# A decoder kernel of two layers on eight cores: a strand of its own for the gating work, expert buffers four deep, a second staging buffer, ScalarE's silu for the second tile's experts, and a new order of all steps

## The chip, the cores and the metric

The chip is one Trainium2. The kernel runs on all 8 of its cores, each with one batch element of 256 tokens and width 128, and the cores exchange nothing. The metric is device microseconds (us) of the slowest core. Engines are named PE (TensorE's matrix products), PEld (its weight loads), DVE (VectorE), ACT (ScalarE), POOL (GpSimd) and SP (the queue that issues the DMAs).

## The reference

All arithmetic is fp32. Six blocks follow each other, and each ends in a residual sum and a layer norm without scale:

```
x = norm(x + linear_attention(x))        # 64 heads of 64, relu(q), relu(k); heads attend to heads of one token
x = norm(x + cross_attention(x, ctx))    # 16 heads of 8, softmax
x = norm(x + experts(x))                 # 8 experts of 256, relu, top 2
x = norm(x + delta_net(x))               # W_in, two convolutions of 4 taps, silu, gated delta rule, gated norm
x = norm(x + prefix_attention(ctx, x))   # elu + 1, cumulative sums over tokens
x = norm(x + experts2(x))                # 8 experts and 2 shared ones
    h1 = x @ W1 + b1; h3 = x @ W3 + b3; y = silu(h1 * h3) @ W2 + b2
```

In delta_net, x @ W_in has two halves. The first, convolved and through silu, gives q, k, v, the gates and g = xs @ W_g. The second, z, is convolved, goes through silu and enters only the last product with W_out. g enters as silu(g), a factor on the normed output of the delta rule.

## The kernel before

The 256 tokens are two tiles of 128 (t = 0, 1). Every part of the work is a strand, a Python generator for each engine that yields after each named step, and the string ORDER, written out by hand at line 127, says in which order the strands' steps are issued. The same order holds on every engine. So each engine has one instruction stream, and the only freedom is how long it waits on semaphores. The strands are F (q, k, v projections), X (context keys, values, prefix sums), G0 and G1 (attention of heads to heads), W0 and W1 (product with Wo), C0 and C1 (cross attention and first experts), D (projections of the delta net for both tiles), K (fillers), S0 and S1 (delta rule: masks, then six levels of a block inversion, then u, o, state), T0 and T1 (gated norm, output, prefix attention, second experts).

PSUM has 8 banks, two tensors of four named back (bb) and front (fb). In G, a group of heads is drained either by DVE straight from PSUM, or, for groups 1 and 3 (STAGED, line 101), by ACT into a staging buffer (g_act, L442), from which DVE takes the norms (L457, L458) and POOL makes the product (g_pool, L469). There is one staging buffer, in f_h, so the second staged copy waits for POOL's product of the first. The DVE norms of group i write rnorm's half i % 2, and wait for POOL's product of group i - 2.

A filler step ("keep", k_pe, L941) issues 3 matmuls of the identity with itself, of 128x128, which the trace shows as 6 MATMUL rows; nobody reads the result. There are 18 such steps: 4 of the 8 of PREP lie in D, the rest of them at the start of S, and 10 in the T0 strand's stretch before its experts.

In D, line 919 makes the first half of x @ W_in and line 920 the second. The first half's convolution is 4 DVE instructions (L1132, then L1135 three times). The convolution of z is the same 4 instructions reading PSUM bank fb[2], and it stands, with the silu of g (L1160), in DVE's step S0.kk, between the masks (L1150 to L1154) and the first level (L1170, L1172). Its tanh and that of g are ACT's in S0.kk and S1.kk, with the load of the exp and tanh table (L1069) ahead; the silu of z is in DVE's step S1.kk (L1163), and the product with g_norm_w (L1232, POOL) in S1.decay. The matmuls of S1.kk write all of the front banks and so wait for these readers.

An expert e of T (t_pe, t_act, t_dve) is: PE h1 and h3, 4 matmuls of 128x128 (L1304, 8 rows of the trace); ACT h1 = 0.5 * h1 + bias, twice (L1363); DVE h1 * (h3 + b3), twice (L1440); ACT tanh of it (L1377); DVE (tanh + 1) * it, which is silu because of the halved h1 (L1446); PE the product with W2, 2 matmuls (L1322, 4 rows). ACT and DVE do the second half of expert e - 1 in the step of e, PE that of e - 2. h1s and hs have two places per tile (e % 2), so L1363 of e waits for L1446 of e - 2. T0 has one pair of PSUM banks for h1 and h3, T1 two pairs. DVE adds the experts' outputs in bursts: four at step 5, three at step 8, the rest at step 11 (L912). The gating (softmax, top 2) is some 15 small DVE instructions in the first three steps, with two exps of ACT (L1368).

SP issues the load of the first experts' weights (f_w, 2 MB, into f_sb, a part of wqkv_sb) when W0's product is done.

## Time and profile before

| | us |
|---|---|
| median of three runs | 260.21 |
| all three | 258.7, 270.28, 260.21 |
| the profiled execution | 261.59 |
| its span, first to last instruction, core 6 | 260.0 |
| spans of the eight cores | 254.6 to 260.0 |
| busy in the span: PE, DVE, ACT, POOL | 209.6, 138.2, 73.6, 32.4 |

The span is the slowest core's; the execution's own time is 1.59 us more. All rows below are of core 6, in us from the start of its span, where nothing else is said. By the line numbers, its stages are F to 59, G and W to 101, C from 90 to 152, D from 152 to 163, S from 161 to 204, T0 and T1 from 191 to the end, with T0's experts from 208.6 and T1's alone from about 232.

### The profile page before, as it was taken

The page shows a single profiled execution, that of the slowest core. Times are in us where ns is not written, and L with a number is a line of the kernel's source. Part 1 is how long each engine was busy: PE and PEld are TensorE (multiplying, and loading weights), DVE is VectorE, ACT ScalarE, POOL GpSimd, SP SyncE. Part 2 cuts the span into 40 slices and gives each one's busy share as a digit, 9 for nine tenths or more (in the row PEclk, how much of TensorE's full clock was granted, in tenths as well). Part 3 has the DMA queues.
Part 4 walks back from the last instruction along what each step waited for, and adds up shares of the span by engine and source line. Part 5 has one row for each costly group of instructions (what it writes and reads, how often), then busy time and mean ns, then how long its engine had stood idle before and what let it go on. Part 6 is the DMA issues. An engine that isn't in the chain of part 4 may idle for free.

```text
span 260.0 us, 7955 instructions; the slowest of 8 cores (254.6 to 260.0 us)
## 1 busy us (share of the span) xinstructions
PE 209.6 (81%) x3112; PEld 183.5 (71%) x3112; DVE 138.2 (53%) x391; ACT 73.6 (28%) x192; POOL 32.4 (12%) x42
## 2 busy tenths in 40 slices
PE   1999999894798867686999859778989979876952
PEld 1888998883697745664799747657877967666851
DVE  3574245634543115473056645876564576776773
ACT  1001423131111100054366405432211144444440
POOL 0000100000653100000000010228120200010000
PEclk9999999999579988799599959999999999999996
DMA  6999999910000550000007900000000000000000
GB/s 145 268 287 320 275 256 250 227 49 5 3 5 3 155 175 1 3 4 0 3 0 232 372 5 0 0 4 5 5 3 0 3 1 3 0 3 3 0 1 20
DMA packets 5124, 20.08 MB, mean 77 GB/s; under 512 B 480, under 2 KB 1376, under 8 KB 4576
## 3 DMA queue, kind: packets, MB, share of 16 engines
q1 hardware_dynamic: 4944, 19.45, 26.1%
q8 instruction: 25, 0.41, 0.7%
q10 hardware_dynamic: 144, 0.13, 0.1%
q14 instruction: 11, 0.09, 0.1%
HBM read 19.45 MB, written 0.13 MB: 75 GB/s over the span
## 4 chain that ended last, share of the span: by engine, by line
PE 56%; DVE 19%; issue 13%; ACT 5%; POOL 2%; DMA 2%; DVEq 1%; POOLq 0%; ACTq 0%
PE front L349 11%; PE front L340 6%; PE front L483 5%; PE back L941 3%; DVE q_sb L1440 3%; DVE q_sb L1446 2%; PE front L429 2%; ACT q_sb L1363 2%; DMA x_inT<-in_xT 2%; PE back L705 2%; PE front L705 1%; PE back L723 1%; PE front L676 1%; DVE res L912 1%; PE front L723 1%
## 5 line engine op out<-in xcount | busy, mean ns | idle before, releaser
L349 PE MATMUL front<-x_inT,wqkv_sb 128*64 128x128 f32 x512 | 30.4, 274 | 1.8 <-issue 1.8
L349 PEld LDWEIGHTS front<-x_inT,wqkv_sb 128*64 128x64 f32 x512 | 28.4, 137 | 3.8 <-issue 3.5
L1304 PE MATMUL back<-xT,v_sb 128*128 128x128 f32 x120 | 18.0, 284 | 4.4 <-DVE q_sb L1440 3.0
L532 POOL TENSOR_TENSOR mv<-mv,mhalf 128x1 f32<-128x1 f32 x12 | 6.6, 548 | 117.1 <-DVE mv L528 117.1
L483 PE MATMUL front<-wqkv_sb,o_sb 64*64 64x128 f32 x512 | 18.2, 289 | 3.6 <-issue 3.6
L340 PE MATMUL front<-x_inT,wqkv_sb 128*128 128x256 f32 x64 | 16.5, 425 | 5.3 <-DMA x_inT<-in_xT 5.3
L394 DVE SCALAR_TENSOR_TENSOR q_sb<-front,ksum 128x1024 f32<-128x1024 f32 x8 | 9.8, 1224 | 18.5 <-PE front L349 18.5
L1304 PEld LDWEIGHTS back<-xT,v_sb 128*128 128x128 f32 x120 | 15.1, 191 | 6.4 <-issue 6.1
L365 ACT ACTIVATE v_sb<-front 128x1024 f32<-128x1024 f32 x8 | 8.4, 1050 | 39.4 <-PE front L349 39.4
L483 PEld LDWEIGHTS front<-wqkv_sb,o_sb 64*64 64x64 f32 x512 | 15.7, 144 | 5.1 <-issue 4.9
L340 PEld LDWEIGHTS front<-x_inT,wqkv_sb 128*128 128x128 f32 x64 | 13.8, 217 | 7.6 <-issue 5.3
L469 POOL TENSOR_TENSOR o_sb<-f_h,rnorm 128x896 f32<-128x896 f32 (+1 forms) x4 | 9.8, 2456 | 45.9 <-DVE rnorm L458 45.9
L1363 ACT ACTIVATE q_sb<-back,small_sb 128x128 f32<-128x128 f32 x30 | 9.3, 363 | 14.7 <-DVE q_sb L1446 9.8
L429 PE MATMUL front<-v_sb,q_sb 64*64 64x66 f32 x360 | 8.8, 261 | 5.5 <-issue 1.9
L384 DVE SCALAR_TENSOR_TENSOR f_h<-front,f_h 128x512 f32<-128x512 f32 x15 | 10.4, 691 | 4.5 <-PE front L340 2.4
L429 PEld LDWEIGHTS front<-v_sb,q_sb 64*64 64x64 f32 x360 | 8.0, 171 | 6.3 <-issue 6.3
L1440 DVE SCALAR_TENSOR_TENSOR q_sb<-back,small_sb,q_sb 128x128 f32<-128x128 f32 x30 | 9.1, 345 | 4.8 <-ACT q_sb L1363 3.8
L1322 PE MATMUL front<-v_sb,q_sb 128*128 128x128 f32 x40 | 6.8, 292 | 5.4 <-DVE q_sb L1446 4.6
L1242 POOL TENSOR_TENSOR wqkv_sb<-wqkv_sb,small_sb 128x256 f32<-128x256 f32 x12 | 9.4, 802 | 8.5 <-PE front L984 4.3
L1322 PEld LDWEIGHTS front<-v_sb,q_sb 128*128 128x128 f32 x40 | 5.2, 190 | 6.9 <-issue 6.7
L442 ACT ACTIVATE f_h<-front 128x924 f32<-128x924 f32 (+1 forms) x4 | 3.5, 886 | 18.5 <-PE front L429 15.1
L1446 DVE SCALAR_TENSOR_TENSOR q_sb<-q_sb 128x256 f32<-128x256 f32 x20 | 8.3, 418 | 0.3 <-ACT q_sb L1377 0.3
(364 smaller groups left out, 424.6 us busy)
## 6 DMA issues: line engine op xcount, KB each, us to landing
wqkv_sb<-in_w_qkv SPq DMA_DIRECT2D x4, 1024.0 KB, 20.6
wqkv_sb<-in_w_o SPq DMA_DIRECT2D x8, 512.0 KB, 18.8
v_sb<-in_g_w SPq DMA_DIRECT2D x1, 3840.0 KB, 14.9
wqkv_sb<-in_w_qkv SPq DMA_DIRECT2D x8, 256.0 KB, 7.2
wqkv_sb<-in_f_w SPq DMA_DIRECT2D x1, 2048.0 KB, 12.1
small_sb<-in_small SPq DMA_DIRECT2D x1, 1519.0 KB, 19.7
small_sb<-in_small SPq DMA_DIRECT2D x1, 836.0 KB, 13.1
x_inT<-in_xT ACTq DMA_DIRECT2D x1, 128.0 KB, 4.0
```

The costliest lines, as they stand in the source:

```text
L340: mm = nc.tensor.matmul(fb[m % 4][:, k * S:(k + 1) * S], wqkv_sb[:, 0, (2 * m + k) * P:(2 * m + k + 1) * P], x_inT[:, :], start=True, stop ...
L349: mm = nc.tensor.matmul(double[half * HALF:(half + 1) * HALF, i // 4, (i % 4) * P:(i % 4 + 1) * P], wqkv_sb[:, w, (8 * m + i) * HA:(8 * m ...
L384: ins = nc.vector.scalar_tensor_tensor(acc, bank[:, :], 0.0, acc, ALU.max, ALU.add)
L394: ins = nc.vector.scalar_tensor_tensor(q_sb[:, :, 8 * m:8 * m + 8], double[:, :, :].rearrange("p b (i u) -> p u (b i)", u=P), 0.0, ksum[:, ...
L429: mm = nc.tensor.matmul(double[ch * HALF:(ch + 1) * HALF, h, k * VW:(k + 1) * VW], q_sb[rows, u, :], v_sb[rows, u, :], start=True, stop=True)
L469: nc.gpsimd.tensor_tensor(out_place(t, first, count), slots(stage, count)[:, :, :, 0:HA].rearrange("p h n j -> p j h n"), rnorm[:, t, i % ...
L483: mm = nc.tensor.matmul(double[jh * HALF:(jh + 1) * HALF, ch, 0:D], o_sb[rows, t, jh * (HA // 2) + j, :], (wo_early, wo_later)[j // (HA // ...
L1304: mm = nc.tensor.matmul(hidden_bank(t, e, w)[:, tile(kf)], g_sb[:, w, a:a + P], xT[:, tile(t)], start=True, stop=True)
L1322: mm = nc.tensor.matmul(bank[2 + place[0]][:, tile(place[1])], hs[:, t, j % 2, kf, :], g_sb[:, 2, a:a + P], start=(kf == 0 and j <= E), st ...
L1363: ins = nc.scalar.activation(h1s[:, t, e % 2, kf, :], hidden_bank(t, e, 0)[:, tile(kf)], ACT.Identity, bias=b1[:, n:n + 1], scale=0.5)
L1440: ins = nc.vector.scalar_tensor_tensor(h1s[:, t, e % 2, kf, :], hidden_bank(t, e, 1)[:, tile(kf)], b3[:, n:n + 1], h1s[:, t, e % 2, kf, :] ...
L1446: nc.vector.scalar_tensor_tensor(hs[:, t, j % 2], hs[:, t, j % 2], 1.0, h1s[:, t, j % 2], ALU.add, ALU.mult).then_inc(tsem["h_ready"][t], 1)
```

## The change

- **Staging.** A second staging buffer lies in f_sb. The second staged copy of a tile no longer waits for POOL's product of the first; tile 1 waits for tile 0's product out of the same buffer. As f_sb is in use longer, SP issues f_w's load after W1's product and all of G1's.
- **Strand Z.** The work on z and g leaves S0.kk, S1.kk and S1.decay. ACT copies both out of PSUM (two new Copy instructions, 128x256 and 128x384), S1.kk's matmuls wait for the two copies only, and convolution, tanh, silu and the product with g_norm_w follow as steps of their own, reading SBUF. The convolution now stands behind S0's fourth level on DVE.
- **Experts.** h1s and hs have four places. For tile 1, ACT computes the function Silu itself: scale 1 and unhalved bias at L1363, no DVE instruction L1446. For it ACT loads a table after the second exp of the gating, ahead of T0's last tanh. A halved copy of the first biases (b1_half, one small DVE instruction in X) serves tile 0.
- **Fillers.** Instead of 18 steps there are 32: A and B (4 each) in C0's and C1's stretch, K (12) in D and S0, L (12) in T0's.
- **Order.** ORDER is new throughout. With steps named: G1 runs further ahead of W0; in C, C1.query and C1.score0 come ahead of C0.turned0, C1.shift ahead of C0.values, C1.turned1 ahead of C0.back; C0.turn3 comes ahead of C1's last expert step; S0's level 3 goes ahead of S1's level 0. T0's experts stand to T1's early steps as before; T0.expert10 and T0.expert11 each go one T1 expert earlier.

```diff
@@ -98,6 +99,7 @@
 STAGED = (1, 3)
+DEPTH = 4
@@ -115,7 +117,8 @@
     "D": ["proj", "gates"],
-    "K": ["keep"] * (KEEP_PREP + KEEP_TAIL),
+    "Z": ["lift", "lift2", "conv", "conv2", "tanh", "silu", "scale"],
+    "A": ["keep"] * 4, "B": ["keep"] * 4, "K": ["keep"] * 12, "L": ["keep"] * 12,
@@ -125,13 +128,14 @@
 ORDER = """
-    F:18 X:1 F:5 X:2 F:3 X:2 F:2 X:1 F:2 X:1 F:3 G0:5 G1:2 W0:2 G1:1 W0:1 G1:1 W0:2 G1:1 W0:3 W1:2 W0:2 W1:2 C0:1
-    W1:2 C0:1 W1:1 C0:1 W1:2 C0:1 W1:1 C1:1 C0:1 C1:1 C0:1 C1:1 C0:1 C1:1 C0:1 C1:1 C0:2 C1:1 C0:3 C1:1 C0:1 C1:1
-    C0:1 C1:1 C0:2 C1:1 C0:1 C1:1 C0:1 C1:2 C0:2 C1:1 C0:1 C1:2 C0:1 C1:2 C0:1 C1:1 C0:1 C1:4 C0:1 C1:2 C0:1 C1:2
-    D:1 K:2 D:1 K:2 S0:1 K:1 S0:2 K:3 S0:1 S1:1 S0:1 S1:1 S0:2 S1:1 S0:2 S1:1 S0:2 S1:2 S0:2 S1:1 S0:2 S1:1 S0:1
-    S1:1 S0:1 S1:1 S0:1 T0:1 S1:1 S0:1 S1:1 T0:1 S0:1 S1:2 T0:2 S1:1 T0:2 S1:1 K:1 T0:1 K:2 S1:1 T0:1 S1:1 T0:2 K:1
-    S1:1 K:1 T0:1 S1:1 K:2 T1:1 T0:1 T1:1 T0:1 K:2 T1:1 T0:1 K:1 T0:1 T1:1 T0:2 T1:2 T0:1 T1:1 T0:1 T1:3 T0:2 T1:2
-    T0:1 T1:1 T0:1 T1:2 T0:1 T1:2 T0:1 T1:1 T0:1 T1:3 T0:1 T1:4 T0:1 T1:1 T0:1 T1:3
+    F:18 X:1 F:3 X:2 F:2 X:2 F:2 X:1 F:3 X:1 F:5 G0:5 G1:2 W0:1 G1:2 W0:2 G1:1 W0:5 W1:1 W0:1 W1:3 C0:1 W1:2 W0:1
+    C0:1 W1:1 C0:1 W1:3 C0:1 C1:2 C0:1 C1:1 C0:1 C1:1 C0:1 C1:1 C0:1 C1:1 C0:1 A:2 C0:1 C1:1 C0:1 A:1 C1:1 C0:1 A:1
+    C0:2 C1:1 B:1 C0:1 C1:1 C0:1 B:1 C0:1 C1:1 C0:2 C1:1 B:2 C1:1 C0:1 C1:1 C0:1 C1:1 C0:1 C1:1 C0:1 C1:2 C0:1 C1:1
+    C0:1 C1:3 C0:1 C1:1 C0:1 C1:4 K:1 D:1 K:3 D:1 Z:1 K:4 S0:2 K:1 S0:1 K:3 S0:2 S1:2 S0:2 Z:1 S1:1 S0:3 S1:1 S0:1
+    S1:1 Z:2 S1:1 S0:2 S1:1 S0:2 Z:1 S1:1 S0:1 S1:1 S0:1 Z:1 S1:1 S0:1 S1:1 S0:1 Z:1 T0:1 S1:1 T0:1 S0:1 S1:2 T0:2
+    S1:1 T0:1 S1:1 T0:1 L:2 S1:1 L:1 T0:1 S1:1 T0:1 L:1 T0:1 L:1 T0:1 L:2 T0:2 S1:2 L:3 T1:2 T0:1 T1:1 L:1 T0:1 L:1
+    T0:1 T1:1 T0:2 T1:2 T0:1 T1:1 T0:1 T1:3 T0:2 T1:2 T0:1 T1:1 T0:1 T1:2 T0:1 T1:1 T0:1 T1:1 T0:1 T1:4 T0:1 T1:1
+    T0:2 T1:7
@@ -210,7 +215,9 @@
         kacc = f_h[:, 0:2].rearrange("p a k t -> p a (k t)")
-        stage = f_h[:, :, :, :].rearrange("p a k t -> p (a k t)")[:, 0:2 * OUT_GROUPS[0][1] * VW].rearrange("p (h n) -> p h n", h=2)
+        stage_size = 2 * OUT_GROUPS[0][1] * VW
+        stages = [a[:, 0:stage_size].rearrange("p (h n) -> p h n", h=2)
+                  for a in (f_h[:, :, :, :].rearrange("p a k t -> p (a k t)"), f_sb[:, 0, :])]
@@ -435,11 +444,9 @@
                     act.wait_ge(tsem["out_filled"][t], i + 1)
-                    if staged_before(i):
-                        act.wait_ge(tsem["out_scaled"][t], staged_before(i))
-                    elif t:
-                        act.wait_ge(tsem["out_scaled"][0], len(STAGED))
-                    nc.scalar.activation(stage[:, :, 0:count * VW], out_banks(t, i)[:, :, 0:count * VW],
+                    if t:
+                        act.wait_ge(tsem["out_scaled"][0], staged_before(i + 1))
+                    nc.scalar.activation(stages[staged_before(i)][:, :, 0:count * VW], out_banks(t, i)[:, :, 0:count * VW],
@@ -963,8 +970,7 @@
                 pe.wait_ge(sem["cum_exp"], 1)
-                pe.wait_ge(sem["conv_done"], 2)
-                pe.wait_ge(sem["gate_silu"], 1)
+                pe.wait_ge(sem["lifted"], 2)
@@ -1065,12 +1071,7 @@
             if t == 0:
-                act.wait_ge(sem["g_psum"], 1)
                 nc.scalar.preload_act_table_set("exp_and_others")
-                nc.scalar.activation(d_gs.rearrange("p t h v -> p (t h v)"), fb[3][:, 0:NT * VD], ACT.Tanh, scale=0.5).then_inc(sem["gate_tanh"], 1)
-            else:
-                act.wait_ge(sem["conv_done"], 2)
-                nc.scalar.activation(d_s[:, 1, :], d_c[:, 1, :], ACT.Tanh).then_inc(sem["conv_tanh"], 1)
@@ -1126,16 +1127,61 @@

-        def conv(chain, a, bank):
+        def conv(chain, a, src, taps):
             w = c("d_cw")[:, a * CONV:(a + 1) * CONV]
-            chain(nc.vector.tensor_scalar(d_c[:, a, :], bank[:, 0:S], w[:, 1:2], c("d_cb")[:, a:a + 1], ALU.mult, ALU.add))
-            for j in (0, 2, 3):
-                to, of = slice(max(1 - j, 0), S - max(j - 1, 0)), slice(max(j - 1, 0), S - max(1 - j, 0))
-                ins = nc.vector.scalar_tensor_tensor(d_c[:, a, to], bank[:, of], w[:, j:j + 1], d_c[:, a, to], ALU.mult, ALU.add)
+            for j in taps:
+                if j == 1:
+                    ins = nc.vector.tensor_scalar(d_c[:, a, :], src[:, 0:S], w[:, 1:2], c("d_cb")[:, a:a + 1], ALU.mult, ALU.add)
+                else:
+                    to, of = slice(max(1 - j, 0), S - max(j - 1, 0)), slice(max(j - 1, 0), S - max(1 - j, 0))
+                    ins = nc.vector.scalar_tensor_tensor(d_c[:, a, to], src[:, of], w[:, j:j + 1], d_c[:, a, to], ALU.mult, ALU.add)
                     chain(ins)
-            ins.then_inc(sem["conv_done"], 1)
+                else:
+                    ins.then_inc(sem["conv_done"], 1)
+
+        def z_act(act):
+            act.wait_ge(sem["xz_psum"], 2)
+            nc.scalar.activation(d_z[:, :], fb[2][:, 0:S], ACT.Copy).then_inc(sem["lifted"], 1)
+            yield "lift"
+            act.wait_ge(sem["g_psum"], 1)
+            nc.scalar.activation(d_g[:, :], fb[3][:, 0:NT * VD], ACT.Copy).then_inc(sem["lifted"], 1)
+            yield "lift2"
+            yield "conv"
+            yield "conv2"
+            act.wait_ge(sem["lifted"], 2)
+            nc.scalar.activation(d_gs.rearrange("p t h v -> p (t h v)"), d_g[:, :], ACT.Tanh, scale=0.5).then_inc(sem["gate_tanh"], 1)
+            act.wait_ge(sem["conv_done"], 2)
+            nc.scalar.activation(d_s[:, 1, :], d_c[:, 1, :], ACT.Tanh).then_inc(sem["conv_tanh"], 1)
+            yield "tanh"
+            yield "silu"
+            yield "scale"
+
+        def z_dve(dve, chain):
+            yield "lift"
+            yield "lift2"
+            dve.wait_ge(sem["lifted"], 1)
+            conv(chain, 1, d_z, (1, 0))
+            yield "conv"
+            conv(chain, 1, d_z, (2, 3))
+            yield "conv2"
+            yield "tanh"
+            dve.wait_ge(sem["gate_tanh"], 1)
+            gs = d_gs.rearrange("p t h v -> p (t h v)")
+            nc.vector.scalar_tensor_tensor(gs, gs, 1.0, d_g[:, :], ALU.add, ALU.mult).then_inc(sem["gate_silu"], 1)
+            dve.wait_ge(sem["conv_tanh"], 2)
+            nc.vector.scalar_tensor_tensor(d_s[:, 1, :], d_s[:, 1, :], 1.0, d_c[:, 1, :], ALU.add, ALU.mult).then_inc(sem["silu_done"], 1)
+            yield "silu"
+            yield "scale"
+
+        def z_pool(gps):
+            for step in STEPS["Z"][:-1]:
+                yield step
+            gps.wait_ge(sem["gate_silu"], 1)
+            nc.gpsimd.tensor_tensor(d_gs.rearrange("p t h v -> p (t h) v"), d_gs.rearrange("p t h v -> p (t h) v"),
+                                    c("d_gn").unsqueeze(1).to_broadcast([P, NT * HD, DV]), ALU.mult).then_inc(sem["gate_scaled"], 1)
+            yield "scale"
@@ -1152,15 +1198,6 @@
             nc.vector.tensor_tensor(d_A[:, t], four[:, :, 0:P], d_E[:, t], ALU.mult).then_inc(tsem["ma_ready"][t], 1)
-            if t == 0:
-                dve.wait_ge(sem["xz_psum"], 2)
-                conv(chain, 1, fb[2])
-                dve.wait_ge(sem["gate_tanh"], 1)
-                gs = d_gs.rearrange("p t h v -> p (t h v)")
-                nc.vector.scalar_tensor_tensor(gs, gs, 1.0, fb[3][:, 0:NT * VD], ALU.add, ALU.mult).then_inc(sem["gate_silu"], 1)
-            else:
-                dve.wait_ge(sem["conv_tanh"], 2)
-                nc.vector.scalar_tensor_tensor(d_s[:, 1, :], d_s[:, 1, :], 1.0, d_c[:, 1, :], ALU.add, ALU.mult).then_inc(sem["silu_done"], 1)
@@ -1355,26 +1388,31 @@
                     act.wait_ge(tsem["h_psum"][t], E + 2 * e + 1)
-                    if e >= 2:
-                        act.wait_ge(tsem["h_ready"][t], E + e - 1)
-                    b1 = c("g_b1") if e < E else c("g_bs1")
+                    if e >= DEPTH:
+                        act.wait_ge(tsem["h_ready"][t], E + e - DEPTH + 1)
+                    b1 = small_sb[:, FIRST_BIAS] if t else b1_half
                     for kf in range(KF):
-                        n = (e if e < E else e - E) * KF + kf
-                        ins = nc.scalar.activation(h1s[:, t, e % 2, kf, :], hidden_bank(t, e, 0)[:, tile(kf)], ACT.Identity, bias=b1[:, n:n + 1], scale=0.5)
+                        n = e * KF + kf
+                        ins = nc.scalar.activation(h1s[:, t, e % DEPTH, kf, :], hidden_bank(t, e, 0)[:, tile(kf)], ACT.Identity, bias=b1[:, n:n + 1], scale=0.5 if t == 0 else 1.0)
                     nc.scalar.activation(gate[:, t, 3, :], gate[:, t, 3, :], ACT.Exp).then_inc(tsem["shifted_exp"][t], 1)
+                    if t and e:
+                        nc.scalar.preload_act_table_set("silu_and_others")
                     act.wait_ge(tsem["prod_ready"][t], j + 1)
-                    if j >= 2:
-                        act.wait_ge(tsem["y_psum"][t], E + j - 1)
-                    nc.scalar.activation(hs[:, t, j % 2], h1s[:, t, j % 2], ACT.Tanh).then_inc(tsem["tanh_done"][t], 1)
+                    if j >= DEPTH:
+                        act.wait_ge(tsem["y_psum"][t], E + j - DEPTH + 1)
+                    if t:
+                        nc.scalar.activation(hs[:, t, j % DEPTH], h1s[:, t, j % DEPTH], ACT.Silu).then_inc(tsem["h_ready"][t], 1)
+                    else:
+                        nc.scalar.activation(hs[:, t, j % DEPTH], h1s[:, t, j % DEPTH], ACT.Tanh).then_inc(sem["tanh_done"], 1)
@@ -1437,13 +1475,13 @@
                         n = (e if e < E else e - E) * KF + kf
-                        ins = nc.vector.scalar_tensor_tensor(h1s[:, t, e % 2, kf, :], hidden_bank(t, e, 1)[:, tile(kf)],
-                                                             b3[:, n:n + 1], h1s[:, t, e % 2, kf, :], ALU.add, ALU.mult)
+                        ins = nc.vector.scalar_tensor_tensor(h1s[:, t, e % DEPTH, kf, :], hidden_bank(t, e, 1)[:, tile(kf)],
+                                                             b3[:, n:n + 1], h1s[:, t, e % DEPTH, kf, :], ALU.add, ALU.mult)
                     ins.then_inc(tsem["prod_ready"][t], 1)
-                if 1 <= e <= E + NSH:
+                if t == 0 and 1 <= e <= E + NSH:
                     j = e - 1
-                    dve.wait_ge(tsem["tanh_done"][t], j + 1)
-                    nc.vector.scalar_tensor_tensor(hs[:, t, j % 2], hs[:, t, j % 2], 1.0, h1s[:, t, j % 2], ALU.add,
+                    dve.wait_ge(sem["tanh_done"], j + 1)
+                    nc.vector.scalar_tensor_tensor(hs[:, t, j % DEPTH], hs[:, t, j % DEPTH], 1.0, h1s[:, t, j % DEPTH], ALU.add,
@@ -1535,7 +1573,8 @@
                                      wo_by_part[:, :, k * n:(k + 1) * n, :]).then_inc(sem[wo_loaded[k]], 16)
-                sp.wait_ge(tsem["wo_filled"][0], 1)
+                sp.wait_ge(tsem["out_scaled"][1], len(STAGED))
+                sp.wait_ge(tsem["wo_filled"][1], 1)
```

## Rows read from the trace of the kernel before

**Rows 1.** per core: span and mean granted TensorE clock
```profile
core 1: 254.6 us, clock 0.967
...
core 6: 260.0 us, clock 0.933
```

**Rows 2.** the page's 40 slices, TensorE clock granted
```profile
PEclk9999999999579988799599959999999999999996
```

**Rows 3.** stretches of core 6: us, busy us (instructions) of PE, PEld, DVE, ACT, POOL, clock
```profile
229.80:255.20 25.40, 19.01 (x145) 16.94 (x144) 17.99 (x68) 11.19 (x37) 0.55 (x1) 1.00 0.01 2
208.60:229.80 21.20, 16.67 (x120) 14.18 (x119) 15.37 (x62) 9.74 (x34) 1.50 (x3) 1.00 0.00 1
129.70:148.00 18.30, 18.11 (x146) 16.93 (x146) 10.93 (x47) 11.32 (x39) 1.10 (x2) 1.00 0.52 184
165.80:192.00 26.20, 23.24 (x489) 20.39 (x486) 17.53 (x44) 7.04 (x24) 9.66 (x13) 1.00 0.01 3
```

**Rows 4.** timeline of the second tile's experts
```profile
235.85 0.21 ACT L1368 ACTIVATE gate<-gate 128x8 f32<-128x8 f32 x1 [1.34 <-DVE gate L875]
...
245.28 1.71 DVE L912 SCALAR_TENSOR_TENSOR res<-front,gate,res 128x128 f32<-128x128 f32 x4 [0.24 <-DVE res L1451]
...
247.94 0.62 ACT L1363 ACTIVATE q_sb<-back,small_sb 128x128 f32<-128x128 f32 x2 [2.07 <-DVE q_sb L1446]
...
249.26 0.41 DVE L1446 SCALAR_TENSOR_TENSOR q_sb<-q_sb 128x256 f32<-128x256 f32 x1
249.77 0.62 ACT L1363 ACTIVATE q_sb<-front,small_sb 128x128 f32<-128x128 f32 x2 [0.90 <-DVE q_sb L1446]
...
253.66 1.45 PE L1322 MATMUL front<-v_sb,q_sb 128*128 128x128 f32 x8 [1.23 <-DVE q_sb L1446]
```

**Rows 5.** timeline of staging: start us, us, engine, line, names, shapes [idle before]
```profile
65.80 2.60 POOL L469 TENSOR_TENSOR o_sb<-f_h,rnorm 128x896 f32<-128x896 f32 x1 [39.03 <-DVE rnorm L458]
...
68.49 0.83 ACT L442 ACTIVATE f_h<-front 128x792 f32<-128x792 f32 x1 [3.46 <-POOL o_sb L469]
...
70.48 0.96 DVE L461 TENSOR_TENSOR o_sb<-front,rnorm 128x768 f32<-128x768 f32 x1
...
71.59 1.82 PE L429 MATMUL front<-v_sb,q_sb 64*64 64x66 f32 x56 [1.14 <-DVE o_sb L461]
```

**Rows 6.** the page's DMA issues, the first experts' weights: KB, us to landing
```profile
wqkv_sb<-in_f_w SPq DMA_DIRECT2D x1, 2048.0 KB, 12.1
```

**Rows 7.** line L676 on core 6: ns min/median/max, first and last start
```profile
L676 PE MATMUL front<-q_sb,vpad x64: 393/421/421, 125.9 to 129.1; 128*32 128x128 f32 x64
```

**Rows 8.** the same line on core 1
```profile
L676 PE MATMUL front<-q_sb,vpad x64: 269/273/297, 120.8 to 122.5; 128*32 128x128 f32 x64
```

**Rows 9.** timeline of the T strands before the second tile's experts
```profile
204.78 2.84 PE L941 MATMUL back<-small_sb 128*128 128x128 f32 x24
...
227.12 0.61 DVE L1440 SCALAR_TENSOR_TENSOR q_sb<-back,small_sb,q_sb 128x128 f32<-128x128 f32 x2
```

**Rows 10.** timeline around the projection of the delta net, PE
```profile
152.84 1.19 PE L919 MATMUL back<-xT,small_sb 128*128 128x256 f32 x2 [0.52 <-ACT xT L545]
...
154.68 2.60 PE L941 MATMUL front<-small_sb 128*128 128x128 f32 x12
```

**Rows 11.** timeline around level 0 of the first tile, DVE and PE
```profile
167.34 0.67 DVE L1154 TENSOR_TENSOR wqkv_sb<-back,wqkv_sb 128x512 f32<-128x512 f32 x1
...
169.98 0.52 PE L958 MATMUL front<-small_sb,o_sb 128*128 128x128 f32 x3
...
170.62 0.28 DVE L1170 TENSOR_TENSOR wqkv_sb<-small_sb,wqkv_sb 128x128 f32<-128x128 f32 x1
```

**Rows 12.** timeline of ACT around its third table load
```profile
164.46 0.49 ACT L1063 ACTIVATE wqkv_sb<-back 128x384 f32<-128x384 f32 x1 [1.13 <-PE back L958]
164.97 1.28 ACT L1069 ACT_TABLE_LOAD   x1
166.26 0.49 ACT L1070 ACTIVATE wqkv_sb<-front 128x384 f32<-128x384 f32 x1
```

44 lines of the change are left out of this document (22 added, 22 removed).

## The prediction

> **What bounds the kernel now.** I read the per-core list first. The spans run from 254.6 to 260.0 us, and the clocks go the same way: core 1 has 0.967 and the shortest span, core 6 has 0.933 and the longest [rows 1]. The page's clock row says where: its slices are 6.5 us wide, and the half level (1.2 GHz) stands around 65 to 71 us, 123.5 to 130 and 149.5 to 156 [rows 2]. The busy times by stretch then say which engine each stage hangs on [rows 3]. In C's experts (129.7 to 148.0) PE is busy 18.11 of 18.30 us: nothing but less PE work shortens this stage. In S (165.8 to 192.0) PE has 23.24 of 26.2 and DVE 17.53: PE is nearly the bound and the rest is latency. In T0's experts (208.6 to 229.8) PE has 16.67 and DVE 15.37 of 21.2: nobody is the bound, a loop of waits is. In T1's experts (229.8 to 255.2) the same holds with 19.01 and 17.99 of 25.4. The timeline shows T1's loop [rows 4]: L1363 starts at 247.94 and 249.77, 1.83 us apart, and each time it waits for DVE's L1446 of two experts before (249.26 + 0.41 = 249.67, start 249.77). PE needs less, as worked out below.
>
> So I expect gains where a loop is cut (T1), and little where PE is already full.
>
> **Staging.** In G0, POOL's product of the first staged group ends at 65.80 + 2.60 = 68.40, ACT's second copy waits 3.46 us for it and starts at 68.49, and behind it DVE's product for group 4 starts at 70.48, which PE's next group waits for at 71.59 [rows 5]. The copy can now start at about 66.9, 1.6 us earlier. But the DVE norms of group 3 still wait for POOL at 68.40 (rnorm's half is reused), so DVE's product can start at about 69.5 where it was 70.48. I take -1.0; bounds 0 and -1.6. The later load of f_w costs nothing: it takes 12.1 us [rows 6], W1 ends at about 101, so it lands by about 113, and its first reader comes in C's experts, at about 129.7.
>
> **C: clock against fillers.** The 64 MATMULs of C1.values have a median of 421 ns on core 6 [rows 7] and 273 ns on core 1 [rows 8]. They take 125.9 to 129.1 and 120.8 to 122.5, so the half level costs 1.5 us there, and with the 28 of C1.turned1 ahead of it about 2.6. The A fillers and the order keep PE fed in just this stretch. Against it stand the four B steps. One step is 6 rows, and 24 rows take 2.84 us [rows 9], a pitch of (2.84 - 0.28) / 23 = 0.111 us; a step is 0.67 us and B is 2.7. They stand in a stretch where PE was busy 18.11 of 18.30 [rows 3]; the first falls into the wait for C0's xT, of the others I let 0.3 us fall into waits. That is +1.5 on the path. C net: -2.6 + 1.5 = -1.1. Bounds: -2.6 if B is hidden, +2.1 if the clock was no better (core 1, already fast, can only lose). C0.turn3 ahead of C1's last expert takes a DVE norm of 0.35 us out of the way of C1's last sum: -0.35.
>
> **D.** PE takes up L919 at 152.84, after 0.52 us of waiting for xT [rows 10]. A K step now stands in that wait. At the half level, which the 12 rows in 2.60 us behind it show (0.22 each), it lasts 1.3 us, and so pushes the projection by 0.7; at the full clock by 0.15. I take +0.35. The other new K steps end about when what waits behind them is ready. Bounds 0 and +1.5.
>
> **S: the z convolution.** DVE ends the masks at 167.34 + 0.67 = 168.01. Then come z's convolution and the silu of g, and level 0 starts at 170.62 [rows 11]: 2.6 us of DVE ahead of the first level. But PE's order has S1.decay (L958, 169.98 + 0.52 = 170.50) ahead of S0's level 1, so PE can begin that level at 170.5 where it was 171.25 and 172.2 for its two halves. Following the two tiles through levels 1 to 3, with S1.kk's silu gone too, I get 1.25 us gained at S0's level 3. Then the convolution comes back as four DVE steps of some 0.5 us each from SBUF, 2.0 us, in a DVE pause of about 1.5: 0.5 is given back. The tanhs fall into ACT's pauses (7.04 busy of 26.2 [rows 3]); the two silus of DVE are about 1 us in a pause of 0.9. Net -0.75; bounds 0 and -2.6. L has two steps more than its predecessor in the T0 chain; I count them as hidden, at most +1.3.
>
> **T0's experts.** Four places take L1363's wait for L1446 away. What stays is the loop over the one PSUM pair: L1440 0.61, PE's h3 0.44 and the hand-overs, 1.5 us instead of 1.83. Seven undisturbed experts would give -2.3. But following them one by one, most L1440 start where DVE has just done something else: at 227.12 it starts with no idle time before it, behind T1's norm [rows 9], and others stand behind the burst of four sums or T1's query. Only two come 0.3 us earlier, and half of that is lost again: -0.3. Bounds 0 and -2.3.
>
> **T1's experts.** With four places and no L1446 the loop is gone. ACT needs 0.62 + 0.41 and DVE 0.61 + 0.43 us (its share of the sums) per expert, PE 12 rows of 0.111 us, 1.34. So PE is the bound at 1.34 instead of 1.83, once it runs. The start is dearer: ACT's second gating exp is at 235.85 [rows 4], and behind it now stands a table load, 1.28 us. The third table load shows what one costs: L1063 ends at 164.95, the load starts at 164.97, and the next ACT instruction at 166.26 [rows 12]. So the first silu ends at 235.85 + 0.21 + 1.28 + 0.41 = 237.75 and PE starts on the products at 237.9. Queued behind the load are T0's last tanh, and behind that on DVE T0's L1446 and the rest of T1's gating. From 237.9 PE has 44 rows of L1322 and 56 of L1304 left, 11.1 us, and 0.6 for the gate's transpose and bias product: 249.6. To this I add what I find uncovered when I follow DVE: the late gating 0.5, the burst of four sums (1.71 [rows 4]) 0.8, T0's norm and the burst of three 1.6, in all 2.9. The end is 252.5, where it was 253.66 + 1.45 = 255.1: -2.6. Bounds: -5.5 with all of this covered, +1.3 if only the load remains.
>
> The load is where the Trainium skill speaks against the change. "ScalarE: Activation LUTs", What ACT_TABLE_LOAD costs, says that every switch to another set costs a drain of some 1.38 us besides the load's 1.283. The trace has the 1.28, and between the load and its neighbours 0.02 and 0.01 us, so no drain shows in it. By the page the term would be an estimated -1.2 instead of -2.6, and the time 255.9.
>
> **Sum.** -1.0 - 1.1 - 0.35 + 0.35 - 0.75 - 0.3 - 2.6 = -5.75. The profiled execution took 261.59 (span 260.0 and 1.59 around it) and would take 255.8. It lies 1.4 above the median of the runs shown, 260.21, so I predict 254.5.
>
> **Rivals.**
> (a) The loops were all that bound, and the engines follow when they are cut: staging -1.0, C -1.45, D +0.35, S -2.6, T0 -2.3, T1 -5.5, together -12.5: 247.7. For it: no engine is full in T0 and T1 [rows 3]. Against it: the L1440 that stand behind other DVE work, and S's PE.
> (b) A wash: only T1 gains its 2.6, and what staging, S and C's clock give is taken by fillers. 257.6. For it: C's experts are full of PE work; cores such as 1 lose nothing to the clock there now. Against it: the slowest core has the half level in C, and it is the one that counts.
> (c) Slower than before: the fillers on PE's path. The 14 steps more are 84 rows, 9.4 us at full clock, 0.67 each; the A, B and K steps cost twice that where the clock is at its half level. My other terms, without any filler cost, sum to -7.6. From 12 of the 14 steps on the path the change loses; all of them give 262.0, and 264.7 if D's four new ones run at the half level. For it: C and S are nearly full. Against it: T0's and D's stretches have waits of over 0.5 us where the steps stand.
> (d) It doesn't do what it says: the staged copy could start earlier and nobody gain, as the norms wait for POOL in any case. Then the sum is 1.0 less of a gain, 255.5, inside my range.
>
> **How the numbers follow.** The measurement tells 2% from nothing, which is 5.2 us, so "faster" means under 255.0. My own case gets 0.50 (252.0 to 257.0; (d) is in it), (a) 0.20 (245 to 251), (b) 0.23 (256.5 to 259.5), (c) 0.07. Faster is two thirds of my case, 0.34, and all of (a): 0.54. Slower by over 2% is half of (c), 0.03. The rest, 0.43, is within 2%. For 8 in 10 I take 248.0 to 259.0: it leaves out (c), the lower half of (a) and the edge of (b).
>
> **What would show it.** The second L442 in G0 starts right behind PE's group. Core 6's L676 rows stand at about 275 ns, front as well as back, and the clock row is full in C. L1170 of level 0 follows the masks at once, and the convolution stands beside PE's level 4. In T1's experts no L1446; L1363 some 1.35 to 1.5 us apart except around the bursts; one ACT_TABLE_LOAD of 1.28 us with ACT's silu directly behind. From T1's first h1 to the end of the span some 27.6 us where it was 30.2. From the first projection of D to T0's first expert about 55.0, where it was 55.8. The prediction is wrong if T0's stage is shorter by over 1 us, if C's experts take less than 18 us with the B steps in them, or if the time from C1.values to D's projection grows on every core.

## The result, and the profile after

The changed kernel takes 252.51 us (median of 4 runs, 251.0 to 253.55) where the kernel before takes 261.05 (4 runs beside it): ratio 0.967, 95% interval 0.956 to 0.978, faster by 8.5 us. The forecast was 254.5, range 248.0 to 259.0. One of the four executions before, 270.28, was in a slower state of a die, and so was one each of experiments 8 and 12; ratios and intervals leave such executions out, and without them the medians are 260.21 before, 256.46 in experiment 8 and 250.64 in experiment 12. The profiled execution took 253.13; its slowest core has a span of 251.6.

Per core, span and granted clock (before: [rows 1]):

```profile
core 1: 247.2 us, clock 0.973
core 2: 248.4 us, clock 0.981
...
core 5: 251.6 us, clock 0.965
core 6: 248.5 us, clock 0.972
```

The clock row of the page (before: [rows 2]):

```profile
PEclk9999999999999997699999979999999997999997
```

The page is now that of core 5, with slices of 6.3 us. The slice at 65 and the one at 123.5 to 130 are full. The low one before D is shallower (7, at 145 to 151). The stretch of 94 to 107 is as low as before (7 and 6), and a new low slice stands at 208 to 214, in T0's experts, on two of the eight cores.

Where the time went shows best as stages between first or last starts of named matmuls, median of the eight cores, in us (read from one profile of each kernel):

| stage | before | after | difference | forecast |
|---|---|---|---|---|
| first G matmul to last W matmul | 37.0 | 33.9 | -3.1 | -1.0 |
| last W to C0's first values product | 15.5 | 16.0 | +0.5 | 0 |
| C0's first to C1's last values product | 13.5 | 9.2 | -4.3 | |
| to C's first expert product (that of the gate) | 0.4 | 2.3 | +1.9 | |
| C's experts, to their last product | 19.0 | 19.1 | +0.1 | |
| to D's projection | 4.9 | 4.8 | -0.2 | C in all: -1.45 |
| D's projection to S0's first KK product | 12.4 | 12.2 | -0.1 | +0.35 |
| S0.kk to S0.state | 24.5 | 23.3 | -1.2 | -0.75 |
| S0.state to T0's first expert | 19.0 | 19.9 | +0.9 | 0 |
| T0's to T1's first expert | 21.2 | 21.2 | 0.0 | -0.3 |
| T1's first expert to its last product | 25.0 | 22.0 | -3.0 | -2.6 |

These medians scatter from profile to profile. Nine of the kernels below have the same code and order up to the last W matmul as the changed one. Together the ten profiles put that first stage at 33.9 to 34.8, median 34.2. They start G at 58.7 to 60.6, and the kernel before starts it at 59.9, so no gain ahead of G is shown.

**A pause that went away.** In the kernel before, SP issues the 2 MB load of the first experts' weights at 85.22 on core 6, in the middle of W. Core 6, before, during that load:

```profile
93.10 0.44 PE L483 MATMUL front<-wqkv_sb,o_sb 64*64 64x128 f32 x7
95.94 1.65 PE L483 MATMUL front<-wqkv_sb,o_sb 64*64 64x128 f32 x25 [2.39 <-issue]
```

Its stretch of 93 to 95 us (columns as in [rows 3], then clock, DMA share, GB/s):

```profile
93.00:95.00 2.00, 0.54 (x9) 0.21 (x8) 0.69 (x1) 0.00 (x0) 0.00 (x0) 1.00 0.73 295
```

Changed kernel, core 6, the same 32 rows:

```profile
90.28 1.10 PE L490 MATMUL front<-wqkv_sb,o_sb 64*64 64x128 f32 x32
```

PE stops within a turn of 32 rows for 2.39 us and waits for no engine ("issue"). Between W0's end and C0's values, such pauses of 0.3 to 2.4 us stand on all eight cores of the kernel before, 1.1 us on the median core. On the cores of the thirteen other kernels none of over 0.3 us stands there; they all issue that load only after W1's product and G1. Experiment 8 is among them, with the old order, so it is not the order. The trace also has the transfers of 16 KB that bring instructions. Before, the longest hole between two of them from 80 to 99 us is 6.3 to 8.6 us on the eight cores; in the changed kernel it is 3.7 to 4.0. So these pauses look like PE waiting for its instructions behind the 2 MB. That is argued from their position and not shown, as no run moves the load back by itself. Pauses of the same kind also stand where no load runs (1.6 to 2.2 us near 63 us, on all cores before and six of eight after), so a load is not needed for one.

**T1.** The timeline of core 2 at the start of T1's experts (before: [rows 4]):

```profile
226.88 0.21 ACT L1401 ACTIVATE gate<-gate 128x8 f32<-128x8 f32 x1 [1.34 <-DVE gate L883]
...
227.11 1.28 ACT L1403 ACT_TABLE_LOAD   x1
...
228.41 0.42 ACT L1413 ACTIVATE q_sb<-q_sb 128x256 f32<-128x256 f32 x1
...
228.97 0.68 PE L1355 MATMUL front<-v_sb,q_sb 128*128 128x128 f32 x4 [2.02 <-ACT q_sb L1413]
...
235.83 0.62 ACT L1396 ACTIVATE q_sb<-front,small_sb 128x128 f32<-128x128 f32 x2 [1.02 <-PE front L1337]
...
237.17 0.62 ACT L1396 ACTIVATE q_sb<-back,small_sb 128x128 f32<-128x128 f32 x2 [0.41 <-PE back L1337]
...
238.51 0.62 ACT L1396 ACTIVATE q_sb<-front,small_sb 128x128 f32<-128x128 f32 x2
...
242.75 0.68 PE L1355 MATMUL front<-v_sb,q_sb 128*128 128x128 f32 x4 [1.00 <-ACT q_sb L1413]
```

One load of 1.28 us with the silu right behind it; products start 2.09 after the exp (2.05 was forecast); L1396 stands 1.34 apart (before 1.83), and what it waits for is PE, no longer DVE. The last row tells what is late now: at the end PE waits 1.00 us for ACT's silu.

**Which engine each stage hangs on.** Stretches of core 2: C's experts, S, T0, T1 (before: [rows 3]; columns as there):

```profile
119.60:138.60 19.00, 19.00 (x165) 18.44 (x164) 10.52 (x47) 10.61 (x39) 1.78 (x3) 1.00 0.59 203
162.00:185.00 23.00, 20.37 (x480) 18.20 (x478) 17.11 (x44) 6.82 (x25) 8.35 (x12) 1.00 0.01 3
198.00:219.50 21.50, 17.37 (x129) 15.20 (x129) 15.55 (x62) 9.61 (x34) 2.48 (x4) 1.00 0.00 1
224.50:246.50 22.00, 15.41 (x122) 14.06 (x121) 13.72 (x55) 10.99 (x32) 1.10 (x2) 0.98 0.01 4
```

C's experts are full of PE work, with more rows than before (165 against 146): B stands on the path. T1's stretch holds no such bound: PE is busy 15.41 of 22.

**Staging.** Timeline of core 6 in G0 (before: [rows 5]):

```profile
64.42 2.62 POOL L476 TENSOR_TENSOR o_sb<-f_h,rnorm 128x896 f32<-128x896 f32 x1 [38.35 <-DVE rnorm L465]
...
65.49 0.83 ACT L449 ACTIVATE wqkv_sb<-front 128x792 f32<-128x792 f32 x1 [1.83 <-PE front L438]
...
67.14 0.17 DVE L464 TENSOR_SCALAR rnorm<-wqkv_sb 128x12 f32<-128x12 f32 x1 [1.44 <-POOL o_sb L476]
...
69.28 1.05 PE L438 MATMUL front<-v_sb,q_sb 64*64 64x66 f32 x56 [1.03 <-DVE o_sb L468]
```

The copy now waits for PE's group and not for POOL; the norm still waits for POOL, as rival (d) had it. From POOL's start to PE's next group it is 4.86 us, where it was 5.79 [rows 5]: 0.9 gained in G0.

**C's values products** on core 6 (before 421 ns, [rows 7]):

```profile
L684 PE MATMUL front<-q_sb,vpad x64: 269/273/297, 116.4 to 118.1; 128*32 128x128 f32 x64
```

### The profile page after: what moved, and what is told of

Same layout as the page of the kernel before. It is cut to its first block, busy times and chain, and to the rows that moved or that the text cites. A ratio compares the mean times of both kernels' runs of the same rounds, so it can differ in the third digit from the quotient of the medians.

```text
span 251.6 us, 8100 instructions; the slowest of 8 cores (247.2 to 251.6 us)
## 1 busy us (share of the span) xinstructions
PE 210.4 (84%) x3196; PEld 187.6 (75%) x3196; DVE 135.7 (54%) x382; ACT 75.8 (30%) x195; POOL 31.8 (13%) x42
## 4 chain that ended last, share of the span: by engine, by line
PE 64%; DVE 15%; issue 11%; POOL 3%; ACT 3%; DMA 2%; DVEq 1%; POOLq 0%; ACTq 0%
PE front L358 12%; PE front L349 7%; PE front L490 6%; PE front L948 4%; PE back L948 3%; PE back L1337 3%; DMA x_inT<-in_xT 2%; DVE res L920 2%; DVE q_sb L1478 2%; PE front L438 2%; DVE nmax L805 2%; PE back L731 1%; PE front L713 1%; PE back L713 1%; PE front L731 1%
## 5 line engine op out<-in xcount | busy, mean ns | idle before, releaser
L1337 PE MATMUL back<-xT,v_sb 128*128 128x128 f32 x120 | 18.4, 288 | 4.2 <-DVE q_sb L1478 3.1
L1337 PEld LDWEIGHTS back<-xT,v_sb 128*128 128x128 f32 x120 | 15.5, 195 | 6.2 <-issue 5.9
L490 PE MATMUL front<-wqkv_sb,o_sb 64*64 64x128 f32 x512 | 15.9, 271 | 0.4 <-issue 0.4
L490 PEld LDWEIGHTS front<-wqkv_sb,o_sb 64*64 64x64 f32 x512 | 14.1, 133 | 1.4 <-issue 1.1
L948 PE MATMUL front<-small_sb 128*128 128x128 f32 x96 | 13.0, 288 | 0.0
L948 PEld LDWEIGHTS front<-small_sb 128*128 128x128 f32 x96 | 12.4, 204 | 0.5 <-issue 0.3
L948 PE MATMUL back<-small_sb 128*128 128x128 f32 x96 | 12.5, 279 | 0.0
L438 PE MATMUL front<-v_sb,q_sb 64*64 64x66 f32 x360 | 7.1, 221 | 5.9 <-DVE o_sb L468 3.3
L948 PEld LDWEIGHTS back<-small_sb 128*128 128x128 f32 x96 | 11.5, 192 | 0.3 <-issue 0.2
L438 PEld LDWEIGHTS front<-v_sb,q_sb 64*64 64x64 f32 x360 | 6.3, 133 | 6.7 <-issue 6.7
L476 POOL TENSOR_TENSOR o_sb<-f_h,rnorm 128x896 f32<-128x896 f32 x2 | 5.2, 2625 | 41.5 <-DVE rnorm L465 41.5
L1275 POOL TENSOR_TENSOR wqkv_sb<-wqkv_sb,small_sb 128x256 f32<-128x256 f32 x12 | 8.6, 731 | 6.4 <-DVE wqkv_sb L1196 3.6
```

The lines of the kernel that those rows point to most:

```text
L438: mm = nc.tensor.matmul(double[ch * HALF:(ch + 1) * HALF, h, k * VW:(k + 1) * VW], q_sb[rows, u, :], v_sb[rows, u, :], start=True, stop=True)
L490: mm = nc.tensor.matmul(double[jh * HALF:(jh + 1) * HALF, ch, 0:D], o_sb[rows, t, jh * (HA // 2) + j, :], (wo_early, wo_later)[j // (HA // ...
L948: nc.tensor.matmul(place, ident, ident, start=True, stop=True)
L1275: nc.gpsimd.tensor_tensor(d_Bm[:, t, l % 2], d_L[:, t], c("levels")[:, half(l)].unsqueeze(1).to_broadcast([P, HD, HALF]), ALU.mult).then_i ...
L1337: mm = nc.tensor.matmul(hidden_bank(t, e, w)[:, tile(kf)], g_sb[:, w, a:a + P], xT[:, tile(t)], start=True, stop=True)
```

## The experiments

All twelve were timed in 3 rounds beside the kernel before, four to a chip; ratios are to it (the changed kernel: 0.967), with 95% intervals. Differences in us from the changed kernel's 252.51 are between groups timed at different times, so the ratios and the stages tell more than they do. Their stages come from their profiles as in the table above.

**1. T1's silu taken back, four places kept.** The edit: T1 halves its inputs and uses tanh and DVE's product, as T0 does; no third load.

```diff
-                    b1 = small_sb[:, FIRST_BIAS] if t else b1_half
+                    b1 = b1_half
-                    if t and e:
-                        nc.scalar.preload_act_table_set("silu_and_others")
-                if t == 0 and 1 <= e <= E + NSH:
+                if 1 <= e <= E + NSH:
```

> The changed kernel, but tile 1's experts go through the tanh and DVE's (tanh + 1) * x again, with the halved bias and without the table load; four places stay. Theory 1 (the four places cut the loop, and silu mostly pays for its own table load): the stage from T1's first h1 to its last product, 22.0 us in the changed kernel and 25.0 before, comes to 22 to 23 us, since the start is 1.3 us earlier and DVE then needs 0.61 + 0.41 + 0.43 = 1.45 us per expert against PE's 1.34; the time changes by 0 to +1 us. Theory 2 (what helps is the DVE instruction that silu removes): the stage goes back to 25, the time up by 3 us.

Measured: 254.93 us, ratio 0.973 (0.969 to 0.978). T1's stage is 23.7 on every core (25.0 before, 22.0 changed). So the stage's 3.0 are 1.3 for the places with DVE's product kept, and 1.7 more for the silu, its load already paid. Neither theory's number came out; it lies between.

**2. Two places, silu kept** (`DEPTH = 4` to `DEPTH = 2`).

> The changed kernel with two places for h1s and hs, silu kept. In tile 1 the wait of L1363's successor for expert e - 2 is then one for ACT's own earlier silu, which costs nothing, so T1's stage stays at 22.0 to 22.5. In tile 0 the wait for DVE's last step of e - 2 is back. Theory 1 (most of T0's steps wait for DVE's or PE's other work): T0's stage of 21.2 us grows by 0.1 to 0.5. Rival a (the loop bound T0): it grows by 1.5 to 2.3.

Measured: 252.59 us, ratio 0.967 (0.960 to 0.974). T0's stage is 21.2 as with four places (21.24 against 21.19), T1's 22.0 on the three cores without a half-clock spell. With the silu there the places bring nothing, and in T0 they bring 0.05: T0 was not bound by that loop, and rival (a)'s -2.3 for T0 falls. The two parts of T1 are not additive: either removes the wait for DVE's last product.

**3. A second load in front of T1's** (one line, `preload_act_table_set("exp_and_others")`, ahead of the other).

> The changed kernel with one more table load directly ahead of the silu one. Theory 1: a load costs 1.28 us with no drain around it, and it stands on the path at T1's second step: the span from T1's first h1 to its last product grows by 1.0 to 1.4 us. If each load brings a drain: 2.7 us. If the load is hidden behind PE's other work: 0 to 0.3.

Measured: 255.56 us, ratio 0.977 (0.973 to 0.981), 3.05 above the changed kernel; T1's stage is 24.8 on the median core, 2.8 longer for a load of 1.28. The timeline of its core 2:

```profile
228.67 1.28 ACT L1403 ACT_TABLE_LOAD   x1
229.96 1.28 ACT L1404 ACT_TABLE_LOAD   x1
231.26 0.42 ACT L1414 ACTIVATE q_sb<-q_sb 128x256 f32<-128x256 f32 x1
```

```profile
231.82 0.68 PE L1355 MATMUL front<-v_sb,q_sb 128*128 128x128 f32 x4 [3.32 <-ACT q_sb L1414]
232.66 0.96 PE L1355 MATMUL back<-v_sb,q_sb 128*128 128x128 f32 x4 [0.16 <-DVE q_sb L1485]
233.41 1.91 PE L1337 MATMUL back<-xT,v_sb 128*128 128x128 f32 x8
235.12 1.06 PE L1355 MATMUL front<-v_sb,q_sb 128*128 128x128 f32 x4
```

and its stretch with the granted clock as the third number from the end:

```profile
232.00:236.00 4.00, 3.84 (x21) 3.68 (x21) 2.78 (x11) 1.72 (x6) 0.00 (x0) 0.61 0.00 0
```

Nothing stands between the loads, or between load and silu (0.01 and 0.02 us). The 2.8 are the 1.28 and a spell at the lower of the clock's two levels (1.2 GHz): eight rows of L1337 take 1.91 us where they take 1.06 otherwise. It comes after 3.32 us without a matmul, on all eight cores. The Trainium skill, "ScalarE: Activation LUTs", What ACT_TABLE_LOAD costs, gives 1.283 and a drain of 1.38 for a switch to a different set. The extra load here names the set that is already loaded; if it counted as a switch, the estimate by that page would be 2.66, close to the 2.8. The rows disagree with the split, as the rest is not ACT's but PE's, and starts after the silu.

**4. T0's last tanh ahead of T1's gating exp and load** (T0's expert 10 before T1's expert 1 in the order).

> The changed kernel with T0's step 10 ahead of T1's step 1 on every engine, so that T0's last tanh and DVE's step behind it come ahead of the table load and of T1's gating. Theory 1 (what is queued behind the load costs): T1's stage gets 0.5 to 1.0 us shorter. Rival: the gating is on the path and now starts 0.4 us later, so no change or 0.4 us longer.

Measured: 254.19 us, ratio 0.972 (0.966 to 0.979); T1's stage is 22.3 (+0.3) on the cores without a spell. The stage is as the rival had it: the gating is on the path, and what delays it costs. The times' intervals overlap.

**5. One staging buffer again, order as changed.**

```diff
-                    if t:
-                        act.wait_ge(tsem["out_scaled"][0], staged_before(i + 1))
-                    nc.scalar.activation(stages[staged_before(i)][:, :, 0:count * VW], ...
+                    if staged_before(i):
+                        act.wait_ge(tsem["out_scaled"][t], staged_before(i))
+                    elif t:
+                        act.wait_ge(tsem["out_scaled"][0], len(STAGED))
+                    nc.scalar.activation(stages[0][:, :, 0:count * VW], ...
```

> The changed kernel with one staging buffer again and the waits that this needs; order and all else as changed. From the first matmul of the G turns to the last of W the median core took 37.1 us before and 33.8 after (3.3 less, where 1.0 was forecast for the buffer). Theory 1 (the buffer brings it): that stage comes back to 36 to 37 and the time rises by 2 to 3 us over the changed kernel's 252.5. Rival (the new order of G and W turns, and with it the clock, brought most): the stage takes 34 to 35, the time rises by 0 to 1 us.

Measured: 253.67 us, ratio 0.967 (0.958 to 0.975), the changed kernel's own. First G to last W: 34.5. The ten profiles with two buffers have 33.9 to 34.8, median 34.2, so in the new order no gain from the second buffer is shown; 0.3 is within the scatter. The stage is as the rival had it.

**6. The G and W turns in the old sequence, two buffers** (F and X too; the first two lines of the order). The edit does not quite give the sequence of before. Between the end of W0 and C0's turn the kernel before has two turns of W1, the changed one three, and this one has one.

> The changed kernel with the F, X, G and W turns in the sequence of before, both staging buffers kept. The one-buffer kernel has shown 0.7 of the 3.3 us that the stage from the first G matmul to the last of W lost, so 2.6 are left. Theory 1 (they are the order of the turns): the stage takes 36 to 37 us on the median core (33.8 changed, 37.1 before), the time rises by 1.5 to 2.6. Rival (they are neither, but the clock and the later transfer of f_w): the stage stays within 0.7 of 33.8, the time within 0.7.

Measured: 255.71 us, ratio 0.979 (0.972 to 0.987), 3.2 above the changed kernel; first G to last W 36.1, on the median core. Where some of it goes, the timelines of core 0 show. This kernel:

```profile
85.02 1.10 PE L490 MATMUL front<-wqkv_sb,o_sb 64*64 64x128 f32 x32
87.74 0.30 PE L548 MATMUL back<-small_sb,res 128*128 128x128 f32 x1 [1.61 <-DVE res L543]
```

Changed kernel:

```profile
82.84 2.85 PE L490 MATMUL front<-wqkv_sb,o_sb 64*64 64x128 f32 x96
85.62 0.33 PE L548 MATMUL back<-small_sb,res 128*128 128x128 f32 x1
```

Experiment 8, which has the sequence of before (64 rows ahead of the transpose):

```profile
90.31 0.30 PE L547 MATMUL back<-small_sb,res 128*128 128x128 f32 x1 [0.50 <-DVE res L542]
```

L548 transposes C0's normed rows and has to wait for the norm: 1.61 us behind one W1 turn, 0.50 to 0.74 behind two (0.0 to 0.74 in the kernel before), none behind three. So the 1.61, and with it the 3.2 us, belong to this mixture. They are not what the kernel before lost by its order. Experiment 8 is the test of that.

**7. No A and B fillers.** The filler loop runs zero times for these names.

> The changed kernel without the 24 filler matmuls of A and B (nothing computed is left out). Theory 1 (they hold the clock in the C turns): from the first values product of tile 0 to the last of tile 1 goes from 9.2 back to 12 to 13.5 us, the score products (L656) from about 275 to 420 ns on most cores, the stretch behind (to the first expert product, 2.3 us) falls to 0.4, the time rises by 1.5 to 3. Rival (the order of the turns alone shortened C, the fillers only cost their 1.9): C's stretch stays 9 to 10, the stretch behind falls to 0.4 to 1, the time falls by 1 to 2.

Measured: 252.93 us, ratio 0.963 (0.952 to 0.974). Values to values stays 9.2 on five cores and is 10.5 to 10.7 on three; the stretch to the first expert is 1.6 (2.3), C's experts 18.1 (19.1), what follows 4.2 (4.8). On core 6:

```profile
L684 PE MATMUL front<-q_sb,vpad x64: 361/421/423, 117.6 to 120.8; 128*32 128x128 f32 x64
```

Each theory has a half: the order alone took most of the half-clock stretch away, the fillers save 1.5 us on three cores of eight, and they cost 2.2 on all of them. The time of the kernel cannot be told from the changed one's.

**8. The whole sequence up to the end of C as before, no A and B.**

> The changed kernel with every turn up to the end of C in the sequence of before, and without A's and B's fillers; staging buffers, D, S and T as changed. Beside the kernel that has no A and B but the new order (first G matmul to first C expert 51.7 us on the median core, C scores at the half clock on three cores), it tells what the order does to C. Theory 1 (the order alone took the long half-clock spell out of C): values to values back at 12 to 13.5 us, score products near 400 ns on at least five cores, the time 2 to 4 over the changed kernel's. Rival (the order does nothing for C; it was the earlier end of W): values to values 9 to 11, the time within 1.5.

Measured: 257.38 us, ratio 0.984 (0.973 to 0.994). Values to values 13.5, then 0.4, 18.7 and 5.5. From the first values product to D's projection it is 38.3 on the median core, near the 37.8 of before, against 33.5 in experiment 7. The order of the C turns is worth 4.8 there (0.9 of it given back ahead of the values), and it, not a filler, is what kept the clock on most cores: theory 1. On the median core, last W to D's projection takes 53.3 here and 49.4 in experiment 7. Three cores keep the clock from values to values in the old order (11.9 to 12.0 us: two of the kernel before, one here). On them it takes 49.8 to 50.1, and on the five cores of experiment 7 that keep it 48.8 to 49.7. So of the 3.9 about 1 is the order at an equal clock, and about 3 are the clock.

This run also divides the head. It has the old order throughout, with the second buffer and the later load. First G to last W is 35.3 (37.0 before, 34.2 in the new order), and first G to C0's first values product is 50.2 (52.6 before, 49.8 to 51.0 in the new order). So up to C0's values the new order of G and W brings nothing that is seen: its 1.1 is lost again between W and the values. What is gained there, 2.4, came with the second buffer and the later load.

**9. No L fillers** (36 matmuls between S0's state and T's experts).

> The changed kernel without the 36 filler matmuls of L between the state of tile 0 and the experts (nothing computed is left out). Theory 1 (they are cover: without them the experts of T0 begin at half the clock): from the state to the first expert stays 19 to 20 us, T0's stage goes from 21.2 to 22.8 or more on most cores, the time rises by 1 to 3. Rival (they stand on the path): state to first expert falls by 0.5 to 1.5, T0's stage stays at 21.2 on most cores, the time falls by 0.5 to 1.5.

Measured: 254.97 us, ratio 0.972 (0.962 to 0.981), 2.5 above the changed kernel in us, 1.3 by the ratios; the intervals overlap. S0.state to T0's first expert 20.0 (19.9), T0's stage 21.8 (21.2). Core 2 without L, then with it:

```profile
195.00:200.00 5.00, 2.04 (x9) 1.91 (x9) 2.38 (x9) 0.67 (x2) 0.55 (x1) 0.50 0.00 0
200.00:205.00 5.00, 3.79 (x17) 3.52 (x18) 2.54 (x10) 1.35 (x6) 1.39 (x2) 0.50 0.01 2
```

```profile
195.00:200.00 5.00, 5.00 (x47) 4.99 (x45) 2.48 (x10) 0.64 (x2) 1.94 (x3) 1.00 0.01 3
200.00:205.00 5.00, 3.45 (x24) 2.70 (x23) 3.59 (x19) 2.75 (x11) 0.00 (x0) 1.00 0.00 2
```

L keeps the clock at 1.00 where it is 0.50 without; the experts then start at the half level. But L is not free: DVE's step of T0's norm (L543) starts 11.1 us after S0's state in the changed kernel and 10.6 without L (core 2); the half clock behind it then takes that 0.5 back. In the kernel before it started 10.0 after. Before, core 6:

```profile
199.69 0.34 DVE L536 TENSOR_SCALAR res<-res,mv 128x128 f32<-128x128 f32 x1 [0.43 <-POOL mv L532]
```

Changed kernel, core 6:

```profile
188.57 1.60 PE L948 MATMUL back<-small_sb 128*128 128x128 f32 x12
190.10 0.66 PE L1018 MATMUL front<-o_sb,wqkv_sb 64*64 64x48 f32 x8
190.87 0.36 DVE L1230 TENSOR_TENSOR wqkv_sb<-wqkv_sb,front 64x192 f32<-64x192 f32 x1 [0.96 <-PE front L1018]
191.26 0.35 DVE L543 TENSOR_SCALAR res<-res,mv 128x128 f32<-128x128 f32 x1
```

The new order puts a step of S1 (L1230) ahead of the norm on DVE, and 12 rows of L ahead of the products that this step waits for.

**10. z's lift2 and both convolution steps ahead of level 0 again** (three entries of the order moved).

> The changed kernel with the second copy and both halves of the z convolution ahead of the first level of the solve again, where it stood before (on copies still). Theory 1 (VectorE's 2.6 us there hold the levels): from S0.kk to S0.state goes from 23.3 to 24.5 us or more, the time rises by 0.75 to 2.6. Rival (beside waits of the levels it is hidden wherever it stands): the stage stays within 0.3, the time within 0.5.

Measured: 253.17 us, ratio 0.964 (0.953 to 0.974); S0.kk to S0.state 23.4 (23.3). The rival: the place is worth nothing. DVE does start level 0 later, at 161.87 instead of 159.48 on two cores whose DVE ends the masks before it within 0.1 us of each other. Experiment 10 on its core 0:

```profile
161.87 0.28 DVE L1206 TENSOR_TENSOR wqkv_sb<-small_sb,wqkv_sb 128x128 f32<-128x128 f32 x1
...
162.50 0.85 PE L989 MATMUL back<-wqkv_sb 64*64 64x64 f32 x16 [0.56 <-DVE wqkv_sb L1208]
```

Changed kernel, core 6:

```profile
159.48 0.73 DVE L1207 TENSOR_TENSOR wqkv_sb<-small_sb,wqkv_sb 128x128 f32<-128x128 f32 x1
...
161.52 0.53 PE L965 MATMUL front<-small_sb,o_sb 128*128 128x128 f32 x3
161.97 0.68 PE L990 MATMUL back<-wqkv_sb 64*64 64x64 f32 x16
```

But PE takes the next level up at 161.97 or 162.50, since S1's products stand ahead of it in either (L965 above). So 2.4 us of DVE are worth 0.5 to 0.6 there. The end of the stage shows 0.1, as the convolution takes DVE's time later instead.

**11. Fillers in PE's two waits of the T experts**: 5 matmuls ahead of T0's third h3 product, 7 ahead of T1's first y product.

```diff
+                        for _ in range(5 if (t, e, w) == (0, 2, 1) else 0):
+                            nc.tensor.matmul(bank[3][:, 2 * P:3 * P], ident, ident, start=True, stop=True)
...
+                    for _ in range(7 if (t, e) == (1, 2) else 0):
+                        nc.tensor.matmul(bank[3][:, 2 * P:3 * P], ident, ident, start=True, stop=True)
```

> The changed kernel with 5 filler matmuls in tile 0's third expert turn and 7 in tile 1's, in the two stretches in which TensorE waits (1.37 and 2.02 us; a filler takes about 0.24, from two rows of 0.12). Theory 1 (the idle stretches bring the half-clock spells of 1.6 us that two of the eight cores have in T0's stage and two in T1's, and those cores end last): no core has a spell in T1's stage, all eight take 22.0 in it and 21.2 in T0's, the time falls by 0.5 to 1.6. Rival (the clock falls anyway, or the fillers come out longer than the wait): spells stay, or the stages grow by 0.3 to 0.6, the time is the same or 0.5 higher.

Measured: 251.59 us, ratio 0.964 (0.956 to 0.973). No core has a spell: T0's stage is 21.1 to 21.2 and T1's 21.9 to 22.0 on all eight. In the changed kernel cores 0 and 5 took 22.7 and 22.8 in T0's, and cores 1 and 3 took 23.5 and 23.6 in T1's. For T1 this is clear: in the changed kernel and in experiments 2 and 4 to 10, which leave this wait in place, 2 to 5 of the eight cores have a spell there, and with the fillers (11, 12) none of sixteen has. For T0 it is less so, as experiment 5 has no spell there either, without these fillers. Changed kernel, core 1, at T1's start:

```profile
226.20 0.68 PE L1355 MATMUL front<-v_sb,q_sb 128*128 128x128 f32 x4 [2.03 <-ACT q_sb L1413]
227.04 1.19 PE L1355 MATMUL back<-v_sb,q_sb 128*128 128x128 f32 x4 [0.16 <-DVE q_sb L1484]
228.03 1.91 PE L1337 MATMUL back<-xT,v_sb 128*128 128x128 f32 x8
```

With the fillers, core 0:

```profile
227.60 1.73 PE L1347 MATMUL front<-small_sb 128*128 128x128 f32 x14
229.79 0.68 PE L1356 MATMUL front<-v_sb,q_sb 128*128 128x128 f32 x4 [0.47 <-ACT q_sb L1414]
```

The wait is 0.47 instead of 2.03, and the product starts no later. The stages are as theory 1 had them. The 0.9 in the kernel's time agrees, but the intervals overlap.

**12. Experiment 11 without B.**

> As the kernel with fillers in the expert turns of T, and B's 12 fillers left out, A's kept. Without A and B the stretch to the first expert product fell by 0.7, C's experts and what follows them by 1.5, but three of eight cores ran C's scores at the half clock for 1.5 us. Theory 1 (B is what stands on the path, A holds the clock): both gains, no core over 9.3 us from values to values, the time 1.5 to 2.5 below the changed kernel's, more with the T spells gone. Rival (A holds the path as well, or B held the clock): 2 or 3 cores at 10.5, the time within 0.7 of that of the kernel with the T fillers.

Measured: 250.80 us, ratio 0.960 (0.950 to 0.969), the fastest of all. Values to values 9.2 on all eight cores: A alone holds the clock on the three that lost it in experiment 7. Against experiment 11 the stretches behind C's values are 1.9 (2.3), 17.9 (19.1) and 4.3 (5.0): B costs 2.3 on the path. Of this the time shows 0.8, less than theory 1 said; the stage from G to W came out 0.6 longer in this profile, with the same order and instructions, so part of that may be scatter. It beats the kernel before by 4%; that it beats the changed one is shown by the stages, and not by its interval.

## Why the prediction was right, and where not

The time lies 2.0 below the forecast and inside the range. The steps, in their order:

- **Staging, -1.0: the mechanism is seen, its worth is not shown.** The copy waits for PE and the norm for POOL, as said, and G0's chain is 0.9 shorter. But with one buffer in the new order the kernel has the same ratio and a stage within the scatter (5).
- **The load of f_w, put at nothing: this is the step that failed.** The forecast asked only whether the later load lands in time, and it does. It did not ask what the load stood beside in the old place. The pauses of PE beside it were 1.1 us on the median core and 2.39 on core 6, and they are gone. From first G to C0's values 2.4 are gained with the old order kept (8), where 1.0 was forecast. Of that 1.1 fits the pauses; how the rest divides stays open, as neither part was tried alone in the old order.
- **The order of G and W: no term, and none was needed up to C0's values.** It shortens the stage to the last W by 1.1 and loses as much behind it (8).
- **C, -1.1 and -0.35: sizes off, and the cause misplaced.** From the first values product to D it was -2.5, with +0.5 ahead of it. Together that is -2.0 where -1.45 was forecast. The half level in the values products did go (421 to 273 ns). But the forecast laid it to "the A fillers and the order"; the order alone brings 3.9 from W to D, about 3 of it the clock's, near the 2.6 forecast (8), while the fillers save 1.5 on three cores. Cores 1 and 4, which kept the clock before, now take 0.8 and 1.4 longer from last W to D (50.1 before), as the forecast said that such cores can only lose. B, sized at +1.5, costs 2.3 (12). Of the signs of error that the forecast named, one is all but there: from C1's first values product to D's projection the time grew on seven of eight cores (median 27.4 to 27.8; 25.8 without B), and from its last one on all eight. C's experts did not get below 18 with B in them; without B they do (17.9).
- **D, +0.35:** D and the start of S gave -0.1.
- **S, -0.75: the size near (-1.2), the reason not.** The forecast gave it to z's convolution leaving its place ahead of level 0. Put back there, it costs 0.1 (10). What brought the 1.2 stays open; what is left of the change in that place is the silu of g with its wait for ACT's tanh, and S1's z silu. That was not tried by itself.
- **L hidden: not so, and yet worth its place** (9). It holds the norm of T0 up by 0.5 and keeps the clock. Without it the experts of T0 take 0.6 more, and the kernel 1.3 by the ratios; the forecast did not count that. The stretch in which it stands became 0.9 longer: T0's norm starts 1.1 later after the state, about half by L and half by the order of DVE's steps. D's projection to T0's first expert is 55.5 (before 55.9). The forecast said 55.0, though its own terms come to 55.4; the loss of 0.9 here was made good by D and S.
- **T0, -0.3:** 0.05, and no stage over 1 us shorter. Two places do as well (2), so the loop that rival (a) cuts was not the bound.
- **T1, -2.6:** -3.0 on cores at full clock. From T1's first h1 product to the end of the span it is 248.4 - 221.22 = 27.2 on core 2; 27.6 was forecast. The load stood on the path as said (3, 4). What the forecast did not see is that it stretches a wait of PE to 2.0 us, and that the clock then falls on some cores: two of eight took 1.6 longer (2 to 5 of eight in the other profiles with this wait). The silu brings all of the 3.0 by itself, the places 1.3 (1, 2).

The rivals: (b) would have had the other terms cancel; the gain up to C0's values and C's did not. (c) had the fillers on the path: true of B, and of L and A for parts of a us. So the total came near partly by luck: a gain of over 1 us was left out ahead of C, C, D, S and T1 came out 0.4 to 0.6 better each than their terms, and an unforeseen loss of 0.9 stood against them, in a range that had room for all of it.

## What to carry to other kernels

When a change moves a large load, ask what it stood beside in the old place as well as whether it lands in time in the new one. A pause of PE that the profile puts down to "issue", in the middle of a turn and beside a large transfer, is worth a look. Take care that an experiment which restores an old order restores all of it: one W1 turn fewer ahead of one transpose made a wait of 1.61 us that neither kernel has. Read a stage's length against its scatter over kernels that share its code before you price a part of it. A filler is worth its place only inside a wait: B in a full stretch cost 2.3 us, and even L, in waits, cost 0.5 and paid for it by the clock. When an engine is made to wait some 2 us more, look at the clock behind the wait on every core, and not on one.

## What the runs showed of the chip that I had not expected

- After a wait of PE of 2.0 us at T1's start the clock fell on two of eight cores in one profile (changed kernel), on five in another (experiment 2, same wait), and on two to five in those of experiments 4 to 10; after 3.32 us it fell on all eight (experiment 3). Each spell cost 1.5 to 1.6 us of the stage. With the wait cut to 0.47 by fillers no core had one.
- Two ACT_TABLE_LOADs in a row take 1.28 us each, with 0.01 us between them, though the first names the set already loaded.
- While a 2 MB load ran, TensorE paused for 0.3 to 2.4 us in the middle of its matmuls on each of eight cores, with no engine to wait for, and the 16 KB transfers of instructions had a hole of 6.3 to 8.6 us. With the load issued later the longest hole was 3.7 to 4.0 us and the pauses were gone.
